# One core, dictionary replacement and a binary convolution: rounding moved to ScalarE, norms by transposes, X in halves

## The chip, the cores and the metric

The kernel runs on one core of a Trainium2 chip. The metric is the device time of one execution in microseconds (us), lower is better. The profile describes one execution on that core; its times are counted from the first instruction of the span.

## The reference

The input x is [16, 512, 64, 64] in fp32. Two residual layers follow each other, each behind a group norm of 32 groups.

```python
# layer 0
f_norm = x / jnp.linalg.norm(x, axis=1, keepdims=True)          # x here is _gn(x)
d_norm = negative_dict / jnp.linalg.norm(negative_dict, axis=1, keepdims=True)
dist = (1.0 - jnp.einsum('bchw,nc->bnhw', f_norm, d_norm)) * 0.5
index = jnp.argmin(dist, axis=1)
replace_map = (jnp.min(dist, axis=1, keepdims=True) < 0.625)
out = x * (1.0 - replace_map) + negative_dict[index] * replace_map
x = x_before + out
# layer 1, again on _gn(x); binarize is sign()
out = conv3x3_depthwise(binarize(x), binarize(w_dw))
out = batchnorm1(out)
out = conv1x1(binarize(out), binarize(w_pw))
out = batchnorm2(out)
x = x_before + out
```

So layer 0 takes, for each of the 4096 pixels of an image, the nearest of 512 dictionary rows and puts it in place of the normed pixel where it is near enough. Layer 1 is a sign, a 3x3 depthwise convolution, a sign and a 512x512 pointwise convolution.

## The kernel before

**Tiles.** The 512 channels are four chunks `k` of 128 partitions. An image is eight blocks of 512 pixels (eight rows of 64), and a block is four tiles `t` of 128 pixels. All work is written as one list of steps: a step is one tile, 32 steps are one image, 16 images are followed by one more period in which only layer 1 of the last image is left. Every engine has its own loop over the same steps, and semaphores tie them together. X holds two images in fp32, `X[:, image % 2]`; an image's layer 1 runs 8 steps and more behind its layer 0, beside layer 0 of the next image.

**Layer 0 of a block g.** ScalarE (ACT) norms chunk t of block g + 1 in step t (`norm_chunk`, L503), writes its fp16 high part (`high`, L511) and its square (`square`, L516). GpSimd (POOL) makes the fp16 low part (`low`, L394) and adds the four squares up (`add_squares`, L387) into `sq_sum`. TensorE (PE) multiplies with the dictionary in three fp16 products (`products`, L901 to L903), 12 matmuls of 512 columns a step, into `sim`. In the middle of the last step of a block, `norms` (L887) multiplies the four 128x128 parts of `sq_sum` by a column of ones, so that `misc[:, 0:4]` holds the squared norm of each pixel, with pixels on partitions. VectorE (DVE) copies these four columns (`take_norm`, L711), takes the eight largest similarities of each pixel (`top`, L716), their places (`where`, L721), and after the block's fourth step decides in `choose` (L729 to L735, four small operations on 128x4, three of which wait for one before) which pixels are replaced and which row of the DRAM `table` they need. POOL then gathers the rows by four indirect DMAs (`gather`, L427). One block later PE spreads the decision over the channels (`spread_kept`, L914, into the same `misc`) and transposes the gathered rows back (`transpose_back`, L925), DVE keeps the normed value where nothing is replaced (`keep`, L743, with `g_sel` made again by ACT in L523), and adds to X (`residual`, L751).

**Layer 1.** A unit `i` is one channel chunk of one block pair (upper and lower half of the image); there are 16 in an image, one every second step, and one every step in the last period. ACT writes the signs of the two halves as 2^-7 and 1 (`signs`, L541), POOL adds them into one plane (`pack`, L417), PE runs nine matmuls with diagonal weights (`depthwise`, L945) into `dwp[i % 2]`. The sum is an integer for the lower half plus an integer over 128 for the upper half. DVE takes them apart: `round_lower` (L758) writes the rounded sum into `lower` as bf16, `take_lower_off` (L764) subtracts it. ACT takes both signs (`mids`, L553, two steps after the unit), PE multiplies by the pointwise weights (`pointwise`, L957), DVE adds the result to X (`finish`, L773), POOL has added the bias (`add_bias`, L403). `depthwise` of unit i waits until the `mids` of unit i - 2 are done, since there are two `dwp` tiles.

**The order in a step.** On DVE: `round_lower`, `finish`, `take_lower_off`, then (last step of a block) `take_norm`, `top`, `keep`, `where`, `residual`, `choose`, one `chunk_stats` (L648) of the image after next. On ACT: signs of the next step's unit, `norm_chunk`, `mids`, `g_again`, `high`, `square`. On POOL: `gather` in the first step of a block, then `pack`, `add_squares`, `low`, `add_bias`.

**Transfers.** The SP queue issues stores of finished parts of X, loads of image q + 2 into the same place two steps later, and the stream `x_next` (256 KB each, two buffers) from which DVE takes the statistics. All in one list, so that a wait of one holds those behind it. `PARTS` says in how many parts a block's X is moved: 1 (1024 KB), or 2 for the last block of either half of an image.

## Time and profile before

| | us |
|---|---|
| median of 3 runs | 2745.17 (2742.18 to 2746.7) |
| the profiled execution | 2744.24 |
| its span | 2742.4 |

| engine | busy us | share | instructions |
|---|---|---|---|
| PE | 2656.1 | 97% | 14192 |
| DVE | 2472.9 | 90% | 5575 |
| ACT | 2101.0 | 77% | 3270 |
| POOL | 2194.0 | 80% | 2189 |

The granted TensorE clock is 0.999 of full speed over the whole span. The profiled execution lies 0.9 us under the median. A share is an average over stages: the first 45 us set up, then layer 0 of the first image runs alone until about 180 us, then both layers run together until about 2640 us, and layer 1 of the last image ends the run.

### The profile page before, as it was taken

The numbers are of one execution on the slowest core, as the hardware profiler recorded it, in microseconds if no ns is written. First come the engines' busy times: TensorE is split into PE (matmuls) and PEld (weight loads), VectorE is DVE, ScalarE is ACT, GpSimd is POOL, SyncE is SP. The second block draws the span as 40 slices with busy tenths as digits, with TensorE's granted clock in tenths as the row PEclk, the third lists the DMA queues.
The fourth block names the chain that finished last, engine by engine and source line by source line (L and its number), as shares of the span: only waits on it lengthen the run. The fifth ranks groups of instructions, "written<-read, shape, count | busy, mean of one in ns | idle before, by whom it ended". The sixth has DMA issues, their size and how long they took to land.

```text
span 2742.4 us, 45760 instructions
## 1 busy us (share of the span) xinstructions
PE 2656.1 (97%) x14192; PEld 1412.1 (51%) x14192; DVE 2472.9 (90%) x5575; ACT 2101.0 (77%) x3270; POOL 2194.0 (80%) x2189
## 2 busy tenths in 40 slices
PE   3989999999999999999999999999999999999989
PEld 1445555555555555555555555555555555555543
DVE  6998999899999999999989999999999989988877
ACT  5777787787878778787777778788787777878765
POOL 2878888788888888888888888887888888888865
PEclk9999999999999999999999999999999999999999
DMA  8344566556656555665665655665665665644334
GB/s 299 97 132 132 202 205 205 198 192 213 214 188 212 200 203 198 221 204 185 215 208 191 227 197 196 205 215 185 215 214 186 210 209 196 206 161 149 122 117 154
DMA packets 244676, 526.29 MB, mean 192 GB/s; under 512 B 22209, under 2 KB 22209, under 8 KB 244418
## 3 DMA queue, kind: packets, MB, share of 16 engines
q1 hardware_dynamic: 201792, 389.07, 39.8%
q0 software_dynamic: 40960, 134.25, 16.5%
q8 instruction: 116, 1.90, 0.3%
q14 instruction: 126, 1.03, 0.1%
q10 hardware_dynamic: 1682, 0.04, 0.0%
HBM read 389.06 MB, written 135.27 MB: 191 GB/s over the span
## 4 chain that ended last, share of the span: by engine, by line
PE 84%; DVE 6%; issue 3%; POOL 3%; DMA 2%; ACT 2%; SPq 0%; ACTq 0%; DVEq 0%; POOLq 0%
PE dwp L945 16%; PE pwp L957 15%; PE sim L901 14%; PE sim L903 14%; PE sim L902 14%; PE back L925 7%; PE misc L887 3%; DMA x_next<-in_x 2%; POOL rows L427 1%; DVE bn L648 1%; PE misc L914 1%; DVE X L773 1%; DVE X L751 1%; POOL g_lo L394 1%; DVE back L743 1%
## 5 line engine op out<-in xcount | busy, mean ns | idle before, releaser
L901 PE MATMUL sim<-dT_hi,g_hi 128*128 128x512 f16 x2048 | 776.1, 379 | 18.5 <-POOL g_lo L394 13.3
L903 PE MATMUL sim<-dT_hi,g_lo 128*128 128x512 f16 x2048 | 776.6, 379 | 0.0
L902 PE MATMUL sim<-dT_lo,g_hi 128*128 128x512 f16 x2048 | 776.5, 379 | 0.0
L516 ACT ACTIVATE sq_ring<-X,aff_q 128x512 f32<-128x512 f32 x512 | 411.9, 805 | 455.0 <-POOL sq_sum L387 455.0
L394 POOL TENSOR_TENSOR g_lo<-g_ring,g_hi 128x512 f16<-128x512 f32 x512 | 594.6, 1161 | 203.8 <-ACT g_hi L511 201.2
L427 POOL DMA_INDIRECT rows<-table,row_at x512 | 494.0, 965 | 254.3 <-DVE row_at L735 119.2
L945 PE MATMUL dwp<-plane,diag 128*128 128x512 bf16 x2304 | 547.3, 382 | 7.7 <-POOL plane L417 6.3
L716 DVE MAX8 tops<-sim 128x8 f32<-128x512 f32 x512 | 354.9, 693 | 149.4 <-PE sim L903 148.8
L957 PE MATMUL pwp<-mid,pw 128*128 128x512 fp8e4 x2048 | 483.8, 379 | 0.4 <-ACT mid L553 0.4
L503 ACT ACTIVATE g_ring<-X,aff_g 128x512 f32<-128x512 f32 x512 | 411.5, 804 | 79.0 <-POOL g_lo L394 77.3
L523 ACT ACTIVATE g_sel<-X,aff 128x512 f32<-128x512 f32 x512 | 411.1, 803 | 20.4 <-DVE back L743 20.0
L743 DVE COPY_PREDICATED back<-misc,g_sel 128x512 f32<-128x512 int32 x512 | 350.9, 685 | 15.7 <-PE back L925 7.0
L773 DVE SCALAR_TENSOR_TENSOR X<-pwp,bn_i,X 128x512 f32<-128x512 f32 x512 | 358.9, 739 | 6.5 <-PE pwp L957 4.2
L721 DVE FIND_INDEX8 top_at<-tops,sim 128x8 uint32<-128x512 f32 x512 | 353.3, 690 | 0.0
L945 PEld LDWEIGHTS dwp<-plane,diag 128*128 128x128 fp8e4 x2304 | 223.5, 97 | 234.8 <-POOL plane L417 7.8
L751 DVE SCALAR_TENSOR_TENSOR X<-back,X 128x512 f32<-128x512 f32 x512 | 343.8, 672 | 0.2
L901 PEld LDWEIGHTS sim<-dT_hi,g_hi 128*128 128x128 f16 x2048 | 213.1, 104 | 246.0 <-issue 21.6
L541 ACT ACTIVATE halves<-X,neg_mean 128x512 bf16<-128x512 f32 (+5 forms) x512 | 338.4, 709 | 0.0
L417 POOL TENSOR_TENSOR plane<-halves 128x512 bf16<-128x512 bf16 (+2 forms) x256 | 296.8, 1159 | 47.8 <-ACT halves L541 37.5
L648 DVE BATCH_NORM_STATS2 bn<-x_next 128x6 f32<-128x512 f32 x448 | 308.3, 688 | 23.8 <-DMA x_next<-in_x 23.2
L387 POOL TENSOR_TENSOR sq_sum<-sq_sum,sq_ring 128x512 f32<-128x512 f32 x256 | 325.4, 1271 | 1.1 <-ACT sq_ring L516 0.9
L903 PEld LDWEIGHTS sim<-dT_hi,g_lo 128*128 128x128 f16 x2048 | 200.0, 98 | 242.6 <-issue 1.0
(92 smaller groups left out, 3354.3 us busy)
## 6 DMA issues: line engine op xcount, KB each, us to landing
x_next<-in_x SPq DMA_DIRECT2D x448, 256.0 KB, 5.8
X<-in_x SPq DMA_DIRECT2D x96, 1024.0 KB, 6.8
out<-X SPq DMA_DIRECT2D x96, 1024.0 KB, 6.1
X<-in_x SPq DMA_DIRECT2D x64, 512.0 KB, 5.8
out<-X SPq DMA_DIRECT2D x64, 512.0 KB, 3.5
rows<-table,row_at POOLq DMA_INDIRECT x512, 5.6
rows<-in_L_conv_negative_dict SPq DMA_DIRECT2D x1, 1024.0 KB, 6.0
X<-in_L_conv_w_pw SPq DMA_DIRECT2D x1, 1024.0 KB, 8.9
```

The lines of the kernel that those rows point to most:

```text
L394: pool.tensor_tensor(g_lo[:, g % 2, k], g_ring[:, k % 2], g_hi[:, g % 2, k], ALU.subtract).then_inc(lo_ok, 1)
L427: pool.indirect_dma_start(rows[:, g % 2, t, :], None, table[:, :], bass.IndirectOffsetOnAxis(row_at[:, g % 2, t:t + 1], 0)).then_inc(gathe ...
L503: a.activation(g_ring[:, k % 2], X[:, slot(g), k, px(b)], ACT.Identity, bias=aff_g[:, slot(g), 1, k:k + 1], scale=aff_g[:, slot(g), 0, k:k ...
L516: a.activation(sq_ring[:, k % 2], X[:, slot(g), k, block_px(g)], ACT.Square, bias=aff_q[:, slot(g), 1, k:k + 1], scale=aff_q[:, slot(g), 0 ...
L523: a.activation(g_sel[:, k % 2], X[:, slot(g), k, block_px(g)], ACT.Identity, bias=aff[:, slot(g), 1, k:k + 1], scale=aff[:, slot(g), 0, k: ...
L743: v.copy_predicated(back[:], misc[:].bitcast(I32), g_sel[:, k % 2]).then_inc(sel_ok, 1)
L773: v.scalar_tensor_tensor(xv, pwp[m % 2][:], bn_i[:, 1, n:n + 1], xv, ALU.mult, ALU.add).then_inc(out_ok, 1)
L901: t_.matmul(sim[t % 2][:], g_h, dT_hi[:, k], start=(k == 0), stop=False)
L902: t_.matmul(sim[t % 2][:], g_h, dT_lo[:, k], start=False, stop=False)
L903: last = t_.matmul(sim[t % 2][:], g_l, dT_hi[:, k], start=False, stop=(k == KC - 1))
L945: last = t_.matmul(dwp[i % 2][:], diag[:, k, tap], plane[:, k, dy:dy + ROWS, dx:dx + W], start=(tap == 0), stop=(tap == 8))
L957: last = t_.matmul(pwp[m % 2][:], pw[:, k, n * P:(n + 1) * P], mid[:, u % 2, k, m // KC], start=(k == 0), stop=(k == KC - 1))
```

## The change

There are five edits. `round_lower` leaves DVE: ACT copies the depthwise sum, scaled by 2^-9, into an fp8 tile `lower`, and the conversion rounds it to a multiple of 2^-9. It stands in ACT's step behind the signs and ahead of `norm_chunk`. `take_lower_off` multiplies by -512 and adds, and stands behind `residual` in DVE's step, ahead of `choose`. `norms` transposes the four parts of `sq_sum` into all 512 columns of `misc`, and DVE sums each group of 128 columns in `take_norm`. `choose` has three operations, two of which wait. Every block of X is moved in two parts of 512 KB, and a load follows its store by three steps.

```diff
@@ -61,9 +61,10 @@
 NU = NB // 2
 HR = H // 2
 BASE = 128.0
+UNIT = 2.0 ** -9
 ROUND = 1.5 * 2 ** 23
 CS = NU * KC
-PARTS = [2 if b % NU == NU - 1 else 1 for b in range(NB)]
+PARTS = [2] * NB
 ORDER = [u + h * NU for u in range(NU) for h in range(2)]
 STEPS = NB * NT
 MEAN_AT = 7
...
@@ -163,7 +164,7 @@
 
         seam = sb("seam", [P, KC, W], BF16)
         halves = sb("halves", [P, 2, 2, ROWS + 1, W], BF16)
-        lower = sb("lower", [P, 2, BP], BF16)
+        lower = sb("lower", [P, 2, BP], FP8)
         mid = sb("mid", [P, 2, KC, 2, BP], FP8)
         dT_hi = sb("dT_hi", [P, KC, ND], FP16)
         dT_lo = sb("dT_lo", [P, KC, ND], FP16)
...
@@ -330,14 +330,14 @@
             ready = [(product_step(q, b % NU, KC * (b // NU) + (i + 1) * (KC // PARTS[b]) - 1) + 1, (q, b, i))
                      for q in range(NI) for b in ORDER for i in range(PARTS[b])]
             stores = by_step(ready)
-            loads = by_step((step + 2, (q + 2, b, i)) for step, (q, b, i) in ready if q + 2 < NI)
+            loads = by_step((step + 3, (q + 2, b, i)) for step, (q, b, i) in ready if q + 2 < NI)
 
             sp.dma_start(dict_rows, dic.rearrange("(k n) c -> n k c", n=P)).then_inc(dict_in, 16)
             sp.dma_start(pw_raw, w_pwT.rearrange("(k c) n -> c k n", c=P)).then_inc(pw_in, 16)
             for b in ORDER:
                 for i in range(PARTS[b]):
                     load(0, b, i)
-            sp.dma_start(table[1:ND + 1, :], dic).then_inc(table_in, 16)
+            sp.dma_start(table[0:ND, :], dic).then_inc(table_in, 16)
             sp.wait_ge(act_setup, KC + 2)
             for b in ORDER:
                 for i in range(PARTS[b]):
...
@@ -545,6 +544,12 @@
                         **norm)
                 ins.then_inc(sign_ok, 1)
 
+            def round_lower(q, i):
+
+                act.wait_ge(dw_ok, q * CS + i + 1)
+                a.activation(lower[:, i % 2], dwp[i % 2][:], ACT.Copy, scale=UNIT,
+                             saturate=False).then_inc(lower_ok, 1)
+
             def mids(q, i, h):
 
                 u, k = i // KC, i % KC
...
@@ -552,7 +557,7 @@
                 at_least(act, pw_ok, 2 * KC * (q * NU + u - 1))
                 a.activation(mid[:, u % 2, k, h], lower[:, i % 2] if h else dwp[i % 2][:], ACT.Sign,
                              bias=bn_b[:, 0, k:k + 1],
-                             scale=bn_i[:, 0, k:k + 1] if h else bn_upper[:, k:k + 1],
+                             scale=(bn_lower if h else bn_upper)[:, k:k + 1],
                              saturate=False).then_inc(mid_ok, 1)
 
             act.wait_ge(dve_setup, 3)
...
@@ -570,6 +575,8 @@
                 for q, i in UNITS.get(step + 1, []):
                     if i:
                         signs(q, i)
+                for q, i in UNITS.get(step - 1, []):
+                    round_lower(q, i)
                 if g + 1 < BLOCKS:
                     norm_chunk(g + 1, t)
                 for q, i in UNITS.get(step - 2, []):
...
@@ -624,6 +631,7 @@
             then(v.scalar_tensor_tensor(bn_i[:], bnv[:, 0:5:4, :], 2.0, bn_s[:], ALU.mult, ALU.mult))
             then(v.tensor_tensor(bn_m[:], bnv[:, 2:7:4, :], bn_i[:], ALU.mult))
             v.tensor_scalar(bn_upper[:], bn_i[:, 0, :], BASE, None, ALU.mult)
+            v.tensor_scalar(bn_lower[:], bn_i[:, 0, :], 1.0 / UNIT, None, ALU.mult)
             v.tensor_tensor(bn_b[:], bnv[:, 1:6:4, :], bn_m[:], ALU.subtract).then_inc(dve_setup, 1)
             dve.wait_ge(act_setup, KC + 2)
             v.memset(x_sums[:], 0.0).then_inc(dve_setup, 2)
...
@@ -708,7 +716,7 @@
 
             def take_norm(g):
                 dve.wait_ge(norm_ok, g + 1)
-                v.tensor_copy(n2[:, g % 2], misc[:, 0:NT]).then_inc(norm_used, 1)
+                v.reduce_sum(n2[:, g % 2], misc[:].rearrange("p (t c) -> p t c", t=NT), AX.X).then_inc(norm_used, 1)
 
             def top(g, t):
 
...
@@ -727,13 +735,12 @@
                 dve.wait_ge(top_used, NT * g + NT)
                 dve.wait_ge(norm_used, g + 1)
                 v.scalar_tensor_tensor(q_min[:], m, 0.0, m, ALU.min, ALU.mult).then_inc(pick, 1)
-                dve.wait_ge(pick, 4 * g + 1)
-                v.scalar_tensor_tensor(taken[:], q_min[:], Q_FACTOR, n2[:, s], ALU.mult,
-                                       ALU.is_lt).then_inc(pick, 1)
-                dve.wait_ge(pick, 4 * g + 2)
-                v.tensor_scalar(kept[:, s], taken[:], -1.0, 1.0, ALU.mult, ALU.add).then_inc(pick, 1)
-                v.scalar_tensor_tensor(row_at[:, s], top_at[:, s, :, 0], 1.0, taken[:], ALU.add,
-                                       ALU.mult).then_inc(pick, 1)
+                dve.wait_ge(pick, 3 * g + 1)
+                v.scalar_tensor_tensor(kept[:, s], q_min[:], Q_FACTOR, n2[:, s], ALU.mult,
+                                       ALU.is_ge).then_inc(pick, 1)
+                dve.wait_ge(pick, 3 * g + 2)
+                v.scalar_tensor_tensor(row_at[:, s], kept[:, s], float(ND), top_at[:, s, :, 0], ALU.mult,
+                                       ALU.max).then_inc(pick, 1)
 
             def keep(g, k):
 
...
@@ -751,18 +758,11 @@
                 v.scalar_tensor_tensor(xv, back[:], 1.0, xv, ALU.mult, ALU.add,
                                        accum_out=x_sums[:, k, g % NB:g % NB + 1]).then_inc(x1_ok, 1)
 
-            def round_lower(q, i):
-
-                dve.wait_ge(dw_ok, q * CS + i + 1)
-                at_least(dve, mid_ok, 2 * (q * CS + i - 1))
-                v.tensor_scalar(lower[:, i % 2], dwp[i % 2][:], ROUND, ROUND, ALU.add,
-                                ALU.subtract).then_inc(lower_ok, 1)
-
             def take_lower_off(q, i):
 
                 dve.wait_ge(lower_ok, q * CS + i + 1)
-                v.tensor_tensor(dwp[i % 2][:], dwp[i % 2][:], lower[:, i % 2],
-                                ALU.subtract).then_inc(upper_ok, 1)
+                v.scalar_tensor_tensor(dwp[i % 2][:], lower[:, i % 2], -1.0 / UNIT, dwp[i % 2][:], ALU.mult,
+                                       ALU.add).then_inc(upper_ok, 1)
 
             def finish(q, u, m):
 
...
@@ -814,12 +814,8 @@
                     group_spread(p + 1)
                 if after == 5:
                     group_variance(p + 1)
-                for q, i in UNITS.get(step - 1, []):
-                    round_lower(q, i)
                 for q, u, m in PRODUCTS.get(step - 1, []):
                     finish(q, u, m)
-                for q, i in UNITS.get(step - 1, []):
-                    take_lower_off(q, i)
                 if g < BLOCKS:
                     if t == NT - 1:
                         take_norm(g)
...
@@ -832,6 +828,8 @@
                     where(g, t)
                 if returned(step):
                     residual(*returned(step))
+                for q, i in UNITS.get(step - 1, []):
+                    take_lower_off(q, i)
                 if after == 3:
                     group_square(p + 1)
                     group_second(p + 1)
...
@@ -884,8 +882,8 @@
                 pe.wait_ge(acc, 3 * g + 3)
                 at_least(pe, sel_ok, KC * (g - 1))
                 for t in range(NT):
-                    last = t_.matmul(misc[:, t:t + 1], sq_sum[:, g % 2, t * P:(t + 1) * P], ones[:],
-                                     start=True, stop=True)
+                    last = t_.transpose(misc[:, t * P:(t + 1) * P], sq_sum[:, g % 2, t * P:(t + 1) * P],
+                                        ident[:])
                 last.then_inc(norm_ok, 1)
 
             def products(g, t, chunks):
...
@@ -906,7 +904,7 @@
 
             def spread_kept(g):
 
-                pe.wait_ge(pick, 4 * g + 3)
+                pe.wait_ge(pick, 3 * g + 2)
                 at_least(pe, sel_ok, KC * g)
 
                 pe.wait_ge(norm_used, min(g + 2, BLOCKS))
```

Left out are the declarations, the row of zeros that moves from the front of `table` to its end, and the counts of semaphores that follow from these edits.

## Rows read from the trace of the kernel before

**Rows 1.** The page's busy times: us, share of span, instructions.
```profile
PE 2656.1 (97%) x14192; PEld 1412.1 (51%) x14192; DVE 2472.9 (90%) x5575; ACT 2101.0 (77%) x3270; POOL 2194.0 (80%) x2189
```
**Rows 2.** The page's chain that ended last, by engine.
```profile
PE 84%; DVE 6%; issue 3%; POOL 3%; DMA 2%; ACT 2%; SPq 0%; ACTq 0%; DVEq 0%; POOLq 0%
```
**Rows 3.** Timeline of PE: start us, duration us, engine, line, operation, tiles, count.
```profile
338.64 0.95 PE L887 MATMUL misc<-ones,sq_sum 128*128 128x1 f32 x8
...
1319.08 0.60 PE L925 MATMUL back<-ident,rows 128*128 128x128 f32 x4
1319.52 0.82 PE L945 MATMUL dwp<-plane,diag 128*128 128x512 bf16 x3
...
2635.49 0.95 PE L887 MATMUL misc<-ones,sq_sum 128*128 128x1 f32 x8
2636.30 0.38 PE L901 MATMUL sim<-dT_hi,g_hi 128*128 128x512 f16 x1
```
**Rows 4.** Waits, 338 to 2635 us: waiter, whom it waited for, total, times, longest.
```profile
POOL rows L427 <- DVE row_at L735: 99.5, 102, 4.1
...
DVE bn L648 <- DMA x_next<-in_x: 23.0, 21, 3.5
...
PE misc L914 <- DVE n L711: 8.4, 10, 1.1
```
**Rows 5.** Groups of instructions: line, tiles, count, busy us, mean ns, idle before.
```profile
L716 DVE MAX8 tops<-sim 128x8 f32<-128x512 f32 x512 | 354.9, 693 | 149.4 <-PE sim L903 148.8
...
L764 DVE TENSOR_TENSOR dwp<-dwp,lower 128x512 f32<-128x512 f32 x256 | 178.9, 699 | 8.4
L758 DVE TENSOR_SCALAR lower<-dwp 128x512 bf16<-128x512 f32 x256 | 172.6, 674 | 20.0 <-PE dwp L945 19.9
...
L711 DVE COPY n<-misc 128x4 f32<-128x4 f32 x128 | 19.9, 156 | 7.4 <-PE misc L887 7.4
```
**Rows 6.** Groups of instructions of ACT that read PSUM.
```profile
L553 ACT ACTIVATE mid<-dwp,bn_b,bn_upper 128x512 fp8e4<-128x512 f32 x256 | 194.8, 761 | 15.9 <-DVE dwp L764 15.9
...
L486 ACT ACTIVATE dT_hi<-sim 128x512 f16<-128x512 f32 x4 | 2.4, 597 | 6.9 <-PE sim L864 6.9
```
**Rows 7.** Timeline of ACT in one block.
```profile
1327.32 0.81 ACT L516 ACTIVATE sq_ring<-X,aff_q 128x512 f32<-128x512 f32 x1 [3.79 <-POOL sq_sum L387]
...
1334.58 0.61 ACT L511 ACTIVATE g_hi<-g_ring 128x512 f16<-128x512 f32 x1
```
**Rows 8.** Timeline of POOL, from one block's gather to the next.
```profile
1318.57 1.02 POOL L427 DMA_INDIRECT rows<-table,row_at  x1 [0.76 <-DVE row_at L735]
...
1335.34 1.16 POOL L394 TENSOR_TENSOR g_lo<-g_ring,g_hi 128x512 f16<-128x512 f32 x1 [0.36 <-ACT g_hi L511]
...
1336.99 1.04 POOL L417 TENSOR_TENSOR plane<-halves 128x448 bf16<-128x448 bf16 x1
1338.78 1.02 POOL L427 DMA_INDIRECT rows<-table,row_at  x1 [0.75 <-DVE row_at L735]
...
2622.57 1.02 POOL L427 DMA_INDIRECT rows<-table,row_at  x1 [0.15 <-issue]
```
**Rows 9.** Timeline of DVE: the choice of the same block.
```profile
1337.47 0.57 DVE L729 SCALAR_TENSOR_TENSOR q_min<-tops 128x4 f32<-128x4 f32 x1
...
1338.35 0.16 DVE L735 SCALAR_TENSOR_TENSOR row_at<-top_at,taken 128x4 uint32<-128x4 uint32 x1
```
**Rows 10.** DMA issues of the page: count, KB each, median us to landing.
```profile
out<-X SPq DMA_DIRECT2D x96, 1024.0 KB, 6.1
...
out<-X SPq DMA_DIRECT2D x64, 512.0 KB, 3.5
```
**Rows 11.** Busy time by window: us, PE, PEld, DVE, ACT, POOL, clock, DMA share, GB/s.
```profile
120.00:180.00 60.00, 55.31 (x312) 30.26 (x312) 56.99 (x148) 42.68 (x65) 47.73 (x44) 1.00 0.46 140
```
**Rows 12.** Timeline of the last image's layer 1: PE.
```profile
2682.28 2.12 PE L945 MATMUL dwp<-plane,diag 128*128 128x512 bf16 x9 [0.39 <-ACT mid L553]
2684.87 2.12 PE L945 MATMUL dwp<-plane,diag 128*128 128x512 bf16 x9 [0.47 <-ACT mid L553]
...
2691.15 2.13 PE L945 MATMUL dwp<-plane,diag 128*128 128x512 bf16 x9
...
2694.84 2.13 PE L945 MATMUL dwp<-plane,diag 128*128 128x512 bf16 x9
```
**Rows 13.** The same stretch: ACT's last sign of a unit, DVE's rounding of the next.
```profile
2683.96 0.76 ACT L553 ACTIVATE mid<-dwp,bn_b,bn_upper 128x512 fp8e4<-128x512 f32 x1
...
2684.44 0.69 DVE L758 TENSOR_SCALAR lower<-dwp 128x512 bf16<-128x512 f32 x1 [1.09 <-PE dwp L945]
```

More of the change, by code:

```diff
@@ L173, in conv_net @@
         ident16 = sb("ident16", [P, P], BF16)
-        ones = sb("ones", [P, 1], FP32)
         group_mean = sb("group_mean", [P, P], FP32)
@@ L179, in conv_net @@
         q_min = sb("q_min", [P, NT], FP32)
-        taken = sb("taken", [P, NT], FP32)
         kept = sb("kept", [P, 2, NT], BF16)
@@ L209, in conv_net @@
         bn_upper = sb("bn_upper", [P, KC], FP32)
+        bn_lower = sb("bn_lower", [P, KC], FP32)
         bn_b = sb("bn_b", [P, 2, KC], FP32)
@@ L364, in _ @@
             pool.memset(group_mean[:], 1.0 / GROUP).then_inc(id_ok, 1)
-            pool.memset(ones[:], 1.0).then_inc(pool_setup, 1)
             pool.memset(plane[:], 0.0).then_inc(pool_setup, 1)
@@ L420, in gather @@
             def gather(g):
-                pool.wait_ge(pick, 4 * g + 4)
+                pool.wait_ge(pick, 3 * g + 3)
                 at_least(pool, back_ok, KC * (g - 1))
@@ L470, in _ @@
             act.wait_ge(zero_ok, 1)
-            act.dma_start(table[0:1, :], zero_row).then_inc(zero_in, 16)
+            act.dma_start(table[ND:ND + 1, :], zero_row).then_inc(zero_in, 16)
             act.wait_ge(dict_in, 16)
@@ L486, in _ @@
                 a.activation(dT_hi[:, k], sim[k % 2][:], ACT.Copy).then_inc(act_split, 1)
-            act.wait_ge(pool_setup, 4)
+            act.wait_ge(pool_setup, 3)
             for k in range(KC):
@@ L856, in _ @@
             t_ = nc.tensor
-            pe.wait_ge(pool_setup, 4)
+            pe.wait_ge(pool_setup, 3)
             pe.wait_ge(dve_setup, 2)
```

## The prediction, made before the changed kernel ran

> **What bounds the kernel now.** I read the page's busy times first, then the chain, then timelines. PE is busy 2656.1 of 2742.4 us [rows 1] and carries 84% of the chain [rows 2], so PE is the bound. But a busy PE could still be badly filled, so the timeline has to say whether its work is back to back. It is: the first matmul row of L887 in the 17th block stands at 338.64 and the one in the last block at 2635.49 [rows 3], 111 block periods of 20.69 us on average. Of these 111, 66 are 20.53, 28 are 20.66 (those with a small matmul of the group statistics) and 17 are longer, together by 12.4 us. The 20.53 are pure matmul work. So a microsecond taken from PE in this stretch is a microsecond gained, until another engine's round takes longer than PE's. The long periods are stalls of PE before `spread_kept`, which waits for DVE's `take_norm`; DVE was late because it waited for the stream `x_next` [rows 4].
>
> The reader is to see three stretches: setup and layer 0 of image 0 alone (to 180 us), where DVE is busy 57.0 of 60 us [rows 11]; the steady part; and the last 105 us, where layer 1 of the last image runs alone.
>
> **Norms by transposes: PE.** The old norms take 2635.49 to 2636.30, 0.81 us a block (the row's own duration includes the end of the pipeline; starts are what counts). Four fp32 transposes of the same shape stand in `transpose_back`: 1319.08 to 1319.52, 0.44 us [rows 3]. The old rows count eight matmuls where the transposes count four. Gain 0.375 us a block. About 117 of the 128 blocks have PE as their bound (all after the first ten or eleven), so 117 x 0.375 = 43.9 us. Were PE the bound everywhere it would be 48.0; if transposes of `sq_sum` cost as much as the old matmuls it would be nothing.
>
> **Norms by transposes: DVE.** `take_norm` was a copy of four columns, 156 ns, and is now a sum over 512 PSUM columns. The nearest row with the same input is `top`, 693 ns [rows 5]; I take 0.69, at least 0.53 more, and no reason allows less than the copy. Behind it on DVE are `top` and all else of the step; PE's `spread_kept` waits for it. PE runs six matmuls (1.29 us) between the norms and `spread_kept`, and semaphore, sum and semaphore come to about 0.9, so 0.35 to 0.45 us of cover are left while DVE is on time. In image 0, where DVE has little to spare [rows 11], 8 x 0.53 less 8 x 0.2 for the shorter choice is up to 2.7 us; I take +2.
>
> **Rounding from DVE to ACT.** DVE loses 256 x 674 ns = 172.6 us [rows 5] and gains 0.53 x 128 = 68 us. The new subtraction is the old shape with a scalar ahead, 699 ns then [rows 5], and I take it as unchanged. So DVE gets lighter by about 100 us. ACT gains 256 copies from PSUM. The nearest row is the copy of `sim` to fp16, 597 ns; the upper bound is the sign of `dwp` with pointer scale and bias, 761 ns [rows 6]. Two activations in a row start about 0.1 us sooner than the first ends, so a copy costs 0.50 us (0.66 at the upper bound). ACT goes from 2101 to some 2240 us of 2700. By shares, nothing. But three places need the order of work.
>
> *The ring of POOL and ACT.* POOL gathers at the start of a block (1318.57), works, and comes to the next gather at 1338.78 with 0.75 us of waiting before it [rows 8]. Its round without that wait is 20.21 - 0.75 = 19.46 us. Over the images, from 112 pairs of such gather rows of which [rows 8] has one, it is 19.18 to 19.56, on average 19.43; only the block with the mean of the image has more, by a wait for DVE. Inside the round there is a stretch where ACT runs without a gap: it starts at 1327.32 when POOL frees `sq_ring`, ends with `high` at 1334.58 + 0.61 [rows 7], and POOL waits 0.36 us for just that [rows 8]. One of the new copies stands in this stretch (behind the signs, last step of a block), the other in the part where ACT idles 3.79 us anyway. So the ring grows by 0.50 to 19.93 us (0.66: 20.09), against PE's new 20.15. What comes on top is the wait for the choice. `q_min` is 0.57 us long and ends at 1338.04, when POOL's `pack` ends at 1338.03 [rows 8, 9]: the small fp32 operation on SBUF was held while POOL ran. So the 0.75 is the rest of `choose` behind `pack`, not slack. Where POOL was late and the choice early, the wait was 0.15 (2622.57) [rows 8]. In the new kernel `take_lower_off` puts the choice 0.6 us later behind PE's similarities, one operation less brings 0.2 back. If POOL keeps its place, it waits 0.56 and the ring would be 20.49; it then falls behind PE's work, the choice finds POOL before `pack`, and the wait shrinks to 0.15, ring 20.08. POOL may fall behind by some 2 us before PE waits for it. So I expect PE's 20.15 to hold with small losses: +2 us for the whole run, ends 0 and +40 (111 x 0.36).
>
> The Trainium skill (SBUF — State Buffer, the section on the diagram of doors) has the rule to this: DVE and GpSimd share a port pair that is locked for a whole instruction, and a DVE operation with two SBUF inputs takes part in it. By that rule, the trace agrees; it would also hold the two choice operations that are left, as my 0.56 does.
>
> *The steady depthwise.* Unit i + 1 comes two steps after unit i, its `mids` two steps later on ACT, the subtraction before that on DVE. ACT comes to the copy about 2 us after the depthwise ends. Cost nothing, the cover is that distance.
>
> *The last period.* Here a unit comes every step. ACT's step is signs, copy of unit i (waits for depthwise i), then both `mids` of unit i - 1, for which depthwise i + 1 waits. Before, the `mids` did not wait for depthwise i, as the rounding stood on DVE. The new round: depthwise start to its consumer 2.16 us (2682.28 to 2684.44), copy 0.50, first sign 0.70, second 0.76 to its end, 0.15 to the next depthwise (2683.96 + 0.76 to 2684.87) [rows 12, 13]: 4.27 us. It was 2.59 in three steps without pointwise work and 3.69 in ten with it (2691.15 to 2694.84) [rows 12]. 3 x 1.68 + 10 x 0.58 = +10.8 us. Where 16 pointwise matmuls stand in a step the round is longer than 4.27 already. With the copy at 0.66, +12.9; if ACT's order hid it, 0.
>
> **The choice in three operations** saves one wait of about 0.2 us on the path to the gather; it is in the sums above.
>
> **X in halves.** The same bytes in the same rows, 160 more DMAs in all on a queue that mostly waits. A store of 1024 KB lands in 6.1 us, one of 512 KB in 3.5 [rows 10], and the late `x_next` pieces stood behind a store and a load of 1024 KB issued together. With halves at different steps and the load a step later, SP waits less for its own stores. The 12.4 us of long periods should shrink; I take 8 back, ends 12.4 and -8 (as many new ones, since every half adds a wait for `finish` ahead of a stream).
>
> The Trainium skill (DMA: Bandwidth & Descriptors, Bandwidth) speaks against it: batch to 1 MiB or more to reach three quarters of the peak. The rows have 1024 KB in 6.1 us and 512 KB in 3.5, so 15% more time per byte; the queues are not full here, and that rule would only make the rival below.
>
> **Sum** against the profiled execution, 2744.2: -43.9 (PE) - 8 (stalls) + 2 (ring) + 2 (image 0) + 10.8 (last period) = 2707.1, and 0.9 more for the median of the runs: 2708.
>
> **Rivals.** (a) *The last period hides the copy* because DVE, freed of rounding, or ACT's order gives more room than I see: 2708 - 10.8, and with all stalls gone 2693. For it: ACT is lightly used there. Against: the queue order is fixed. Chance 0.10. (b) *The ring binds*: the 0.56 stays in part, ring 20.25 to 20.55 in place of 20.15, +11 to +40 us: 2716 to 2745, middle 2725. For it: 0.07 us of room on 20.08. Against: the 0.15 of the late POOL. Chance 0.20. (c) *Halves disturb the stream*: 8 new and 8 not recovered, 2724. Against: the shorter landings. Chance 0.06. (d) *Slower*: the copy costs 0.66 and the choice keeps its place behind `pack`: ring 19.43 + 0.66 + 0.56 = 20.65, the period of before (20.69), so the steady part gains 4 us and the last period loses 12.9: 2755. It decides from a ring of 20.6 us. Chance 0.05. (e) *The transposes save nothing on PE*: 2708 + 44 = 2752. The row of `transpose_back` is the same operation, so 0.02.
>
> The forecast itself (2699 to 2716) has 0.57. The range takes in (a), most of (b) and (c): 2690 to 2731. A difference under 0.2% (5.5 us) can't be told from none. Faster by more: 0.57 + 0.10 + 0.18 + 0.06 = 0.91; within: 0.03; slower: 0.06.
>
> **What would show it.** Right: PE's rows of L887's successor 0.44 us apart from the next product, block periods of 20.15, no waits before `misc` L914; waits of POOL before the gather of 0.15 to 0.6; in the last period depthwise starts 4.3 us apart with ACT's copy waiting for PE; DVE busy about 2370, ACT about 2240. Wrong: block periods of 20.3 and more with PE waiting for `g_lo` or `plane` (ring), or for `x_next` through DVE (halves); a sum on DVE far over 0.7 us; a copy on ACT over 0.66.

## The result and the profile after

The changed kernel takes 2724.16 us (median of 4 runs, 2722.63 to 2727.17), the kernel before 2745.41 us beside it. The ratio is 0.9934, with a 95% interval of 0.9916 to 0.9951. It is faster, as the sign of the forecast had it, but by 18 us (the ratio) to 21 us (the two medians) and not by 37. The time lies inside the range.

The page of the changed kernel: busy times, the chain by engine, and the transfers (count, KB each, median us to landing).

```profile
span 2722.3 us, 44549 instructions
...
PE 2618.1 (96%) x13680; PEld 1353.0 (50%) x13680; DVE 2379.4 (87%) x5192; ACT 2219.5 (82%) x3526; POOL 2191.9 (81%) x2188
...
PE 74%; DVE 8%; POOL 6%; ACT 5%; issue 5%; DMA 1%; ACTq 0%; POOLq 0%; DVEq 0%; SPq 0%
...
out<-X SPq DMA_DIRECT2D x256, 512.0 KB, 3.8
x_next<-in_x SPq DMA_DIRECT2D x448, 256.0 KB, 4.5
```

PE lost 38 us of work and 20.1 us of span. Its share of the chain fell from 84% [rows 2] to 74%: the chain that ended last now runs more often through the other engines. What that costs in time the block periods below have to say. The busy times of DVE and ACT moved as worked out (2370 and 2240 were expected).

The groups of the changed operations: line, tiles, count, busy us, mean ns, idle before.

```profile
L764 DVE SCALAR_TENSOR_TENSOR dwp<-lower,dwp 128x512 f32<-128x512 fp8e4 x256 | 176.8, 691 | 8.4 <-ACT lower L550 8.4
L550 ACT ACTIVATE lower<-dwp 128x512 fp8e4<-128x512 f32 x256 | 148.3, 579 | 29.8 <-PE dwp L943 29.8
L719 DVE TENSOR_REDUCE n<-misc 128x4 f32<-128x512 f32 x128 | 88.2, 689 | 82.1 <-PE misc L885 81.9
```

Each single price was right: the copy on ACT 579 ns (597 was the nearest row), the sum on DVE 689 ns (693), the subtraction 691 (699).

The timeline of PE shows the norms of the 17th and of the last block, the answer to [rows 3].

```profile
338.54 0.60 PE L885 MATMUL misc<-ident,sq_sum 128*128 128x128 f32 x4
338.98 0.38 PE L899 MATMUL sim<-dT_hi,g_hi 128*128 128x512 f16 x1
...
2603.50 0.60 PE L885 MATMUL misc<-ident,sq_sum 128*128 128x128 f32 x4
2603.94 0.38 PE L899 MATMUL sim<-dT_hi,g_hi 128*128 128x512 f16 x1
```

A norm takes 0.44 us, where it took 0.81. By these rows the span falls into four parts (us of the profiled executions; the first part ends where the first norms start):

| part | before | after | difference | forecast |
|---|---|---|---|---|
| to the first norms | 63.0 | 62.0 | -1.0 | 0 |
| 16 blocks | 275.6 | 276.5 | +0.9 | -0.3 |
| 111 blocks | 2296.8 | 2265.0 | -31.8 | -47.6 |
| rest (last period) | 106.9 | 118.8 | +11.9 | +10.8 |

(Forecast: 117 x 0.375 split into 111 and 6 blocks, the stalls and the ring with the 111, image 0 with the 16.) So 15.8 us are missing in the 111 blocks. Over the 13 images from the 17th block on, the mean period of each of an image's eight blocks is:

| block of the image | 1 | 2 | 3 | 4 | 5 | 6 | 7 | 8 |
|---|---|---|---|---|---|---|---|---|
| before | 20.61 | 20.75 | 20.56 | 20.74 | 21.23 | 20.61 | 20.55 | 20.52 |
| after | 20.15 | 20.32 | 20.29 | 20.32 | 20.29 | 20.93 | 20.54 | 20.15 |

The base is 20.15, as forecast, 20.29 where a small statistics matmul is in. The old stall in the fifth block is gone. A new one is in the sixth (0.78 x 13 = 10 us) and the seventh (0.39 x 13 = 5 us), and the last image's last four intervals are 21.36, 21.29, 21.16 and 21.14 (4.4 us over 20.15 together). PE does not wait for the same engine in these places: before the transposes back for DVE's `residual` in the sixth block (7.2 us in the 13 images), but for POOL in the seventh and in the last image. There it looks like this:

```profile
2567.96 0.38 PE L899 MATMUL sim<-dT_hi,g_hi 128*128 128x512 f16 x1 [0.52 <-POOL g_lo L393]
```

The waits from 338 to 2635 us, the answer to [rows 4]:

```profile
POOL rows L426 <- DVE row_at L742: 50.9, 55, 7.3
PEld back L923 <- DVE X L758: 21.3, 30, 1.6
...
PE back L923 <- DVE X L758: 9.4, 15, 1.1
...
DVE bn L656 <- DMA x_next<-in_x: 8.3, 11, 1.2
...
PE sim L899 <- POOL g_lo L393: 4.1, 11, 0.7
```

DVE waits 8.3 us for the stream in place of 23.0. PE no longer waits before `misc`; it waits before the transposes back (`back`), for DVE's `residual`, which has no row in that window before.

### The profile page after: what moved, and what is told of

Same layout as the page of the kernel before. It is cut to its first block, busy times and chain, and to the rows that moved or that the text cites. A ratio compares the mean times of both kernels' runs of the same rounds, so it can differ in the third digit from the quotient of the medians.

```text
span 2722.3 us, 44549 instructions
## 1 busy us (share of the span) xinstructions
PE 2618.1 (96%) x13680; PEld 1353.0 (50%) x13680; DVE 2379.4 (87%) x5192; ACT 2219.5 (82%) x3526; POOL 2191.9 (81%) x2188
## 4 chain that ended last, share of the span: by engine, by line
PE 74%; DVE 8%; POOL 6%; ACT 5%; issue 5%; DMA 1%; ACTq 0%; POOLq 0%; DVEq 0%; SPq 0%
PE dwp L943 16%; PE pwp L955 13%; PE sim L899 12%; PE sim L901 12%; PE sim L900 12%; PE back L923 6%; POOL rows L426 2%; PE misc L885 2%; POOL g_lo L393 2%; ACT g_ring L502 1%; DVE back L750 1%; DVE X L758 1%; DVE bn L656 1%; ACT mid L558 1%; POOL sq_sum L386 1%
## 5 line engine op out<-in xcount | busy, mean ns | idle before, releaser
L750 DVE COPY_PREDICATED back<-misc,g_sel 128x512 f32<-128x512 int32 x512 | 351.0, 686 | 20.1 <-PE back L923 11.8
L899 PEld LDWEIGHTS sim<-dT_hi,g_hi 128*128 128x128 f16 x2048 | 202.6, 99 | 255.6 <-issue 32.7
L416 POOL TENSOR_TENSOR plane<-halves 128x512 bf16<-128x512 bf16 (+2 forms) x256 | 296.4, 1158 | 32.6 <-ACT halves L540 22.2
L923 PE MATMUL back<-ident,rows 128*128 128x128 f32 x2048 | 310.3, 274 | 11.8 <-DVE X L758 11.8
```

What stands on the lines that cost most here:

```text
L750: v.copy_predicated(back[:], misc[:].bitcast(I32), g_sel[:, k % 2]).then_inc(sel_ok, 1)
L899: t_.matmul(sim[t % 2][:], g_h, dT_hi[:, k], start=(k == 0), stop=False)
L923: last = t_.transpose(back[:, t * P:(t + 1) * P], rows[:, g % 2, t, k * P:(k + 1) * P], ident[:])
```

## The experiments

Each time is the median beside runs of the kernel before on the same chip (2741 to 2743 us there); the ratio is to that kernel. The changed kernel's 2724.16 stands beside 2745.41, so a difference to it of a few us is certain only where the block periods show it too.

### Transposes alone

```diff
 # kernel before
-    last = t_.matmul(misc[:, t:t + 1], sq_sum[...], ones[:], start=True, stop=True)
+    last = t_.transpose(misc[:, t * P:(t + 1) * P], sq_sum[...], ident[:])
...
-    v.tensor_copy(n2[:, g % 2], misc[:, 0:NT])
+    v.reduce_sum(n2[:, g % 2], misc[:].rearrange("p (t c) -> p t c", t=NT), AX.X)
```

> The kernel before with the norms by transposes and the sum over 512 columns as its only edit. Theory (PE is the bound, a norm saves 0.375 us): block periods of 20.15 us, 2745 less 44 = 2701 us, stalls of the stream as before. Rival (VectorE's order decides): VectorE still rounds, subtracts and now sums ahead of the fourth tile's maximum, so it comes 0.1 to 0.4 us too late for the spreading of the choice in every block and the gain is 10 to 30 us: 2715 to 2735 us, with PE waiting before the misc matmuls of the spread.

2735.65 us, ratio 0.9976 (0.9966 to 0.9985). The edit that takes 48 us of work from PE gives 7 us. Its waits from 338 to 2600 us:

```profile
PEld misc L914 <- issue: 65.0, 91, 2.5
...
PE misc L914 <- DVE n L711: 28.8, 34, 2.0
...
DVE bn L648 <- DMA x_next<-in_x: 20.2, 18, 2.8
```

This is the rival's mechanism: with the rounding still on DVE, the sum comes too late for the spread of the choice, and all but 1.7 us of the waits of PE's matmuls stand there. But it is not so in every block, as the rival had it. The blocks' periods are 20.20, 20.55, 20.41, 21.21, 21.49, 20.17, 20.73 and 20.26: most is lost in the fourth and fifth block, where the stream is late, and the first and sixth are as short as forecast. The forecast had a norm's 0.375 us as gained wherever PE was the bound; alone it is not.

### Halves alone

```diff
 # kernel before
-PARTS = [2 if b % NU == NU - 1 else 1 for b in range(NB)]
+PARTS = [2] * NB
...
-            loads = by_step((step + 2, (q + 2, b, i)) for step, (q, b, i) in ready if q + 2 < NI)
+            loads = by_step((step + 3, (q + 2, b, i)) for step, (q, b, i) in ready if q + 2 < NI)
```

> The kernel before with X in halves and loads three steps behind as its only edit. Theory (the stalls of blocks 4 and 5 of an image come from x_next pieces behind 1024 KB transfers): waits for x_next fall from 23 us to under 10 and most of the 12.4 us of long periods come back: 2735 us. Rival (they come from VectorE's own work there, the stream only adds): waits fall, the time stays within 3 us of 2745.

2734.22 us, ratio 0.9968 (0.9955 to 0.998). The fifth block falls from 21.23 to 20.66, the waits for the stream to 4.2 us. The issues of `x_next`, first the kernel before, then this run:

```profile
x_next<-in_x SPq DMA_DIRECT2D x448, 256.0 KB, 5.8
```

```profile
x_next<-in_x SPq DMA_DIRECT2D x448, 256.0 KB, 4.5
```

The theory holds: the stalls of before were late stream pieces. Whether the smaller parts or the load one step later brings the pieces sooner no run separates, as both were always edited together. The Trainium skill (DMA: Bandwidth & Descriptors, Bandwidth) has the rule to batch transfers to 1 MiB or more for 75% of the peak or better. The rows agree that a byte costs less in the large ones (6.1 us for 1024 KB, 3.5 for 512 [rows 10]), and the time goes the other way: what counts here is when a 256 KB piece lands.

### The changed kernel with the rounding back on DVE

```diff
 # ScalarE's step
-                for q, i in UNITS.get(step - 1, []):
-                    round_lower(q, i)
...
 # VectorE's step, with the old operations and lower in bf16
+                for q, i in UNITS.get(step - 1, []):
+                    round_lower(q, i)
                 for q, u, m in PRODUCTS.get(step - 1, []):
                     finish(q, u, m)
+                for q, i in UNITS.get(step - 1, []):
+                    take_lower_off(q, i)
...
-                for q, i in UNITS.get(step - 1, []):
-                    take_lower_off(q, i)
```

> The changed kernel with rounding and subtraction back on VectorE at their old places; transposes, halves and the shorter choice stay. Theory (the copy on ScalarE costs 12 us in the last period and 4 us in the last image's blocks, the late choice some more): last stretch after the last norms 107 us in place of 118.8, the last image's blocks 20.2 to 20.7 in place of 21.2, 2705 us. Rival (VectorE has no room for both): PE waits before the spread in most blocks, 2720 us or more.

2712.03 us, ratio 0.9888 (0.9871 to 0.9904): 12 us faster than the full change. The rest after the last norms is 105.4 us in place of 118.8, and the 111 blocks take 2265.7 in place of 2265.0. So in the steady part the move of the rounding gives and takes the same. PE's matmuls wait before `misc` (14.2 us up to 2600) instead of before `back`; by blocks, the fifth rises from 20.29 to 20.93 and the sixth falls from 20.93 to 20.15. All that the move costs in the end is the last period. And the transposes and the halves, 7 and 9 us alone, are worth 31 together (with the shorter choice, which was not measured alone): the halves take most of the late stream away (3.6 us of waits up to 2600), and then DVE's sum is late less often.

The sixth block says where the changed kernel's stall there comes from. DVE in its last step, first in this run, then in the changed kernel:

```profile
602.73 0.67 DVE L757 TENSOR_SCALAR lower<-dwp 128x512 bf16<-128x512 f32 x1
603.44 0.70 DVE L763 TENSOR_TENSOR dwp<-dwp,lower 128x512 f32<-128x512 f32 x1
604.04 0.68 DVE L711 TENSOR_REDUCE n<-misc 128x4 f32<-128x512 f32 x1
605.08 0.70 DVE L716 MAX8 tops<-sim 128x8 f32<-128x512 f32 x1 [0.35 <-PE sim L902]
```

```profile
603.56 0.69 DVE L719 TENSOR_REDUCE n<-misc 128x4 f32<-128x512 f32 x1 [0.72 <-PE misc L885]
604.86 0.70 DVE L724 MAX8 tops<-sim 128x8 f32<-128x512 f32 x1 [0.60 <-PE sim L901]
```

In this run DVE rounds and subtracts mostly while it would otherwise wait for PE, and the work of the step, larger by the rounding, does not hold PE up. In the changed kernel it waits 0.72 and 0.60 us and has the subtraction still to do, behind `residual`.

### The copy made twice

```diff
                 act.wait_ge(dw_ok, q * CS + i + 1)
+                a.activation(spare[:, i % 2], dwp[i % 2][:], ACT.Copy, scale=UNIT, saturate=False)
                 a.activation(lower[:, i % 2], dwp[i % 2][:], ACT.Copy, scale=UNIT,
                              saturate=False).then_inc(lower_ok, 1)
```

> The changed kernel with the copy made twice on ScalarE, the first into a tile that nobody reads. Theory (the ring of GpSimd and ScalarE is 19.93 + 0.15 us, just under PE's 20.15): the ring grows by 0.5 to about 20.45 + 0.15, the periods of blocks to 20.5 to 20.6, the last period by 0.5 in each of 13 steps: 2724 + 45 + 7 = 2775 us. Rival (the ring has slack that I don't see): only the last period grows, 2732 us.

2777.33 us, ratio 1.0126 (1.0109 to 1.0143). The ring of POOL and ACT (gather to gather, less the wait before the gather, mean of 110) is 19.94 us in the changed kernel and 20.42 here. It is then the bound: the wait before most gathers is 0.15 and the periods of the first and last block of an image are 20.56 and 20.51. The ring was worked out rightly, 19.93 + 0.15 against 20.15, and a half microsecond more on ACT costs 53 us. For most blocks POOL was not in the way; its room was about 0.07 us.

### The choice first

```diff
                 if returned(step):
                     residual(*returned(step))
+                if g < BLOCKS and t == NT - 1:
+                    choose(g)
                 for q, i in UNITS.get(step - 1, []):
                     take_lower_off(q, i)
...
-                if g < BLOCKS and t == NT - 1:
-                    choose(g)
```

> The changed kernel with the choice ahead of the subtraction and of the chain of small norm operations in VectorE's step. Theory (a late choice delays the gather, and so GpSimd's ring, in the sixth block of an image): the period of 20.9 to 21.0 there and the long one behind it fall to 20.3, 2724 - 14 = 2710 us. Rival (VectorE's total in that step delays the next transposes back, wherever the choice stands): GpSimd's waits before the gather fall, the period of 20.95 stays, 2722 us.

2719.67 us, ratio 0.9917 (0.99 to 0.9933). The seventh block falls from 20.54 to 20.15, the sixth stays at 20.92. So the late choice cost the seventh block (4.5 us by the medians, 5 by the periods), and for the sixth the rival's signs came: DVE itself is late there. The timeline of DVE in the changed kernel's step that has the norm chain shows it:

```profile
606.90 0.67 DVE L758 SCALAR_TENSOR_TENSOR X<-back,X 128x512 f32<-128x512 f32 x1
...
607.50 0.69 DVE L764 SCALAR_TENSOR_TENSOR dwp<-lower,dwp 128x512 f32<-128x512 fp8e4 x1
608.10 0.17 DVE L689 RECIPROCAL quot<-root 128x4 f32<-128x4 f32 x1
...
609.07 1.00 DVE L705 TENSOR_SCALAR aff<-dev 128x4 f32<-128x4 f32 x1
...
610.85 0.17 DVE L742 SCALAR_TENSOR_TENSOR row_at<-kept,top_at 128x4 uint32<-128x4 bf16 x1
610.93 0.69 DVE L656 BATCH_NORM_STATS2 bn<-x_next 128x6 f32<-128x512 f32 x1
611.53 1.39 DVE L773 SCALAR_TENSOR_TENSOR X<-pwp,bn_i,X 128x512 f32<-128x512 f32 x2
```

and PE's wait that follows:

```profile
615.45 0.66 PE L923 MATMUL back<-ident,rows 128*128 128x128 f32 x4 [0.62 <-DVE X L758]
```

It is the order more than the total, though: with the rounding back on DVE the step holds more work and PE does not wait. Two things stand between this `residual` and the next here and not there: the subtraction (0.60 us from start to start) and one small operation that takes 1.00 in place of 0.17 (`aff<-dev`). With the choice first the chain takes 1.5 us and not 2.4, but another small operation is the long one:

```profile
607.24 1.01 DVE L742 SCALAR_TENSOR_TENSOR row_at<-kept,top_at 128x4 uint32<-128x4 bf16 x1
```

So the sixth block keeps its length in either order. What each of the two costs was not measured apart; the subtraction back ahead of the sum, with the copy on ACT, was not run.

### The norm chain two steps later

```diff
-                if after == 7:
+                if after == 9:
```

> The changed kernel with the chain of seven small norm operations two steps later, in a step without choice, sum and subtraction. Theory (late choice) and rival (VectorE's total) both expect the period of 20.95 in the sixth block to go: 2712 us. If it stays, neither holds.

2771.27 us, ratio 1.0109 (1.0092 to 1.0125), and the sixth block takes 22.83, the seventh 21.45. Neither theory had it. The reason is on DVE and POOL. First DVE, the chain in its new step, then POOL at the same time:

```profile
629.84 0.71 DVE L693 TENSOR_TENSOR quot<-var,quot 128x4 f32<-128x4 f32 x1
630.58 1.08 DVE L697 TENSOR_TENSOR std<-quot,root 128x4 f32<-128x4 f32 x1
...
631.91 0.85 DVE L705 TENSOR_SCALAR aff<-dev 128x4 f32<-128x4 f32 x1
632.80 1.20 DVE L709 SCALAR_TENSOR_TENSOR aff<-gm,aff 128x4 f32<-128x4 f32 x1
```

```profile
629.26 1.27 POOL L386 TENSOR_TENSOR sq_sum<-sq_sum,sq_ring 128x512 f32<-128x512 f32 x1
630.49 1.16 POOL L393 TENSOR_TENSOR g_lo<-g_ring,g_hi 128x512 f16<-128x512 f32 x1
631.62 1.12 POOL L402 TENSOR_SCALAR X<-X,bn_b 128x1024 f32<-128x1024 f32 x1
632.72 1.26 POOL L386 TENSOR_TENSOR sq_sum<-sq_ring 128x512 f32<-128x512 f32 x1
```

Four small operations of DVE end where a POOL operation ends: 630.55 with 630.53, 631.66 with 631.65, 632.76 with 632.74, 634.00 with 633.98. An operation on 128x4 that takes 0.16 to 0.2 us alone takes up to 1.2, and a chain of them that waits one for the other meets a new POOL operation each time. The two reciprocals between them are not held (0.17 and 0.18 us). The chain takes 4.8 us here on average of 15 images, 2.4 in the changed kernel, 1.55 before. The Trainium skill (SBUF — State Buffer, SBUF: two separate sides) has the rule of a port pair that one of DVE and GpSimd holds for a whole instruction, which on DVE's side concerns operations with two SBUF inputs and those in a two-port mode. By that rule the trace agrees for the three held operations with two inputs and for the reciprocals with one; `aff<-dev` has one input and is held, and in which mode it ran no run here shows.

Not all of the loss is the chain itself. In 8 of the 13 seventh blocks the granted clock lies in part on the lower of its two levels (1.2 GHz), behind a wait of PE of up to 2.6 us; they take 21.87 us on average, the five others 20.77.

### The norm chain one step later

```diff
-                if after == 7:
+                if after == 8:
```

> The changed kernel with the chain of eight small norm operations one step later: in the first step of a block, while GpSimd issues its gathers. Two steps later the chain took 4.5 us on VectorE in place of 1.6, as each of its operations waited for a GpSimd operation to end. Theory (the period of 20.93 in the sixth block comes from these small operations standing where GpSimd runs, and from the choice behind them): beside the gathers they take 0.2 us each, the sixth block falls to 20.2 to 20.3 and the seventh from 20.54 to 20.15, 2724 - 15 = 2709 us. Rival (it is VectorE's total in whatever step has the chain): the stall moves one block on, 2722 us or more.

2723.02 us, ratio 0.9936 (0.9918 to 0.9955): the rival, no gain. The sixth block falls to 20.36, but the seventh rises to 20.83, and the chain takes 2.9 us. It starts late in the step, where the gathers are nearly out and POOL's tensor operations follow.

### The bias of the last but one image

```diff
-    return step + (0 if q == NI - 1 else 2 if q == NI - 2 or step % NT == 0 else 3)
+    return step + (0 if q == NI - 1 else 2 if (q == NI - 2 and i >= CS - KC) or step % NT == 0 else 3)
```

> The changed kernel with the bias of the last but one image's first three block pairs at the steps that the other images use. Theory (in the last image that bias, 1.1 us on GpSimd, stands inside its ring, which is 20.9 to 21.15 there and binds since the copy came): the last four full blocks fall from 21.2 to 20.2-20.3, 2720 us. Rival (something else slows these blocks): 2724 us.

2719.07 us, ratio 0.9921 (0.9904 to 0.9938). The last four intervals fall to 20.15. In the changed kernel the ring is 20.86 to 21.15 there, now 19.65 to 19.92. Before the change it was 20.40 to 20.67 there, about PE's 20.53, so it cost little; the copy put 0.5 on it and the transposes took 0.375 from PE. The theory holds; by these periods it is worth 4.4 us.

### In the last image, the signs ahead of the copy

```diff
                 for q, i in UNITS.get(step - 1, []):
-                    round_lower(q, i)
+                    if q < NI - 1:
+                        round_lower(q, i)
...
                     mids(q, i, 1)
                     mids(q, i, 0)
+                for q, i in UNITS.get(step - 1, []):
+                    if q == NI - 1:
+                        round_lower(q, i)
```

> The changed kernel where ScalarE, for the last image only, takes the signs of the unit before ahead of the copy that waits for PE. Theory (the signs queued behind that copy hold the next depthwise): starts of the last depthwise groups 3.7 us apart again and 2.6 to 3.1 where there is no pointwise work, 2724 - 9 = 2715 us. Rival (the extra hop from VectorE to ScalarE and back costs it): 2724 us.

2713.51 us, ratio 0.9897 (0.9881 to 0.9914), 10.7 us faster than the changed kernel. PE in the last period, first the changed kernel, then this one:

```profile
2682.87 2.12 PE L943 MATMUL dwp<-plane,diag 128*128 128x512 bf16 x9 [0.42 <-ACT mid L558]
2687.14 2.12 PE L943 MATMUL dwp<-plane,diag 128*128 128x512 bf16 x9 [0.42 <-ACT mid L558]
```

```profile
2686.14 2.13 PE L947 MATMUL dwp<-plane,diag 128*128 128x512 bf16 x9
2689.83 2.13 PE L947 MATMUL dwp<-plane,diag 128*128 128x512 bf16 x9
```

And ACT in the changed kernel, where the copy waits and both signs stand behind it:

```profile
2685.03 0.60 ACT L550 ACTIVATE lower<-dwp 128x512 fp8e4<-128x512 f32 x1 [1.19 <-PE dwp L943]
2685.52 0.80 ACT L558 ACTIVATE mid<-lower,bn_b,bn_lower 128x512 fp8e4<-128x512 fp8e4 x1
2686.22 0.77 ACT L558 ACTIVATE mid<-dwp,bn_b,bn_upper 128x512 fp8e4<-128x512 f32 x1
```

The starts are 4.27 us apart, as worked out ahead, and 3.69 with the signs first. It is the order, and hardly the extra hop: that is left in the two steps without pointwise work, which take 3.07 us in place of 2.59 before, 1 us together.

### Four orders together, and three

```diff
 # choice first, bias, signs first as above, and in the run of four
-                if after == 7:
+                if after == 8:
```

> The changed kernel with four orders changed together: choice ahead of the subtraction, the norm chain beside the gathers, the bias of the last but one image at the usual steps, and in the last image the signs ahead of the copy that waits. If the costs are those of four separate places they add up: 2724 - 15 (chain and choice) - 4 (bias) - 11 (last period) = 2694 us. If they share a cause, 2700 to 2706 us.

2746.65 us, ratio 1.0012 (1.0001 to 1.0023): all gain gone. The sixth block takes 24.29 us. The choice first lets POOL start its gathers sooner, so the chain one step later now lies wholly beside POOL's tensor operations and takes 5.1 us. PE waits up to 3.2 us for the `residual` behind it, and in 9 of the 13 images its granted clock then falls to the lower level for a part of the block. Such sixth blocks take 24.76 us on average, the four others 23.23, so some 14 us of the loss come by way of the clock. One of the nine (us, PE, PEld, DVE, ACT, POOL, clock, DMA share, GB/s):

```profile
625.00:629.00 4.00, 3.54 (x11) 1.84 (x12) 4.00 (x8) 2.96 (x5) 0.81 (x1) 0.57 0.06 23
```

> The changed kernel with three orders changed: choice ahead of the subtraction, the bias of the last but one image at the usual steps, and in the last image the signs ahead of the copy that waits. The norm chain stays in its step. Theory (three separate costs, and the chain beside GpSimd's tensor work spoilt the run of four): 2724 - 4.5 (choice) - 5 (bias) - 10.7 (last period) = 2704 us, chain 1.5 us long, sixth block still 20.9. Rival (they hang together, as the choice first makes GpSimd earlier and so changes what the others meet): 2712 us or more.

With the chain back in its old step: 2701.16 us, ratio 0.9852 (0.9835 to 0.9868), 23 us under the changed kernel and the fastest of all. The chain is 1.5 us, the sixth block still 20.86, the rest after the last norms 104.5 us. The sum of the three single gains was 20.3 us. So they add up, to within the few us that such differences are certain to, and are separate costs.

### Parts undone in the changed kernel

```diff
 # first run: norms by matmuls with ones, take_norm a copy of 4 columns, as before
 # second run: PARTS and loads as before
-PARTS = [2] * NB
+PARTS = [2 if b % NU == NU - 1 else 1 for b in range(NB)]
```

> The changed kernel with the norms by matmuls with ones and the copy of four columns again; halves, the copy on ScalarE and the shorter choice stay. Theory (with PE's work at 20.53 a block the ring has room and VectorE's late steps are covered): periods 20.53 to 20.66 throughout, halves as in the run with halves alone (2734 us) and 12 us more in the last period: 2747 us, so the transposes are worth 23 us here. Rival (the transposes are worth their full 44 us): 2768 us.

2759.44 us, ratio 1.0058 (1.0042 to 1.0075). The transposes are worth 35 us inside the change, 31.6 of them in the 111 blocks (2296.6 against 2265.0), where 41.6 were booked. The estimate of 2747 missed: the sixth block is 21.22 and the last image 21.28 to 21.16 here too, which the halves alone do not have, so these two losses come with the copy and the late subtraction whatever PE's norms cost; and the rest after the last norms is 123 us. The windows of that stretch, changed kernel first, then this one (us, PE, PEld, DVE, ACT, POOL, clock, DMA share, GB/s):

```profile
2660.00:2710.00 50.00, 45.76 (x195) 18.54 (x195) 23.68 (x34) 33.64 (x54) 23.85 (x32) 0.97 0.29 107
```

```profile
2693.00:2747.00 54.00, 48.07 (x199) 18.89 (x196) 24.14 (x35) 35.09 (x56) 25.77 (x34) 0.91 0.26 98
```

> The changed kernel with X moved as before, six of eight blocks of an image whole and loads two steps behind. Theory (late x_next pieces hold VectorE, which now has less room before the spread of the choice): waits for x_next back to 20 us and more, 2724 + 9 = 2733 us. Rival (VectorE, freed of the rounding, covers them): 2726 us.

2742.92 us, ratio 1.0002 (0.9991 to 1.0013): without the halves nothing is gained at all, twice what the theory had. DVE's waits for the stream up to 2600 us are 55.6 us, and the fourth and fifth block take 20.99 and 20.89.

## Why the prediction was right and wrong

**PE's saving per norm, and the prices of the new operations** were right (0.44 us; 579, 689 and 691 ns), and so was the base period of 20.15. The shorter choice was not: it has one operation less, but two waits as before, and ends 0.08 us sooner (`q_min` to `row_at` 0.39 from start to start, 0.47 before), not 0.2. Where the choice stands behind `pack`, the wait before the gather is 0.69, not 0.56. **That each such microsecond is gained** was wrong as a rule: alone the transposes give 7 us. Inside the change 35 of the 43.9 arrive. I had weighed the cover of DVE's sum for one block on time (0.35 to 0.45 us), not for a block with a late stream piece.

**The last period** was right: 4.27 us a unit by the working and in the trace, +10.8 against +11.9. One interval of the changed kernel is 5.37 us long, 1.1 over the others, and the granted clock in it is 0.68 on average:

```profile
2660.41:2665.78 5.37, 5.37 (x17) 2.09 (x18) 0.73 (x1) 3.51 (x6) 2.54 (x3) 0.68 0.00 0
```

That is as much as the last period takes over the forecast.

**The ring** was right in size (19.93; measured 19.94, and 20.42 with a second copy) and its wait before the gather nearly (0.15 to 0.5 in most blocks). But the term "+2 us for the whole run" is the step that failed, and with it a wait that the prediction put at nothing: PE's for DVE's `residual` behind the late subtraction. I took the ring as one number per image, 19.18 to 19.56 in all blocks but one, and left out two places. In the last image the bias stands inside the ring, and the trace of before had rings of 20.40 to 20.67 there; adding the 0.5 would have given 20.9 to 21.2 and 4 us. And in the sixth block of an image DVE's step holds the sum, the late subtraction, the chain and the choice; I had put the choice 0.6 us later, but not asked who waits for the `residual` of the next steps. Measured, these are 10 us in the sixth block (DVE late), 5 in the seventh (the choice late, so the gather late, and POOL with it) and 4 in the last image (the ring itself). The stalls of before did come back (fifth block 21.23 to 20.29), so the 12.4 us were gained and some 22 new ones lost: 41.6 + 12.4 - 22.2 are the 31.8 measured.

**The halves** were the largest misjudgement in worth: booked as 8 us, they give 9 alone and 19 inside the change.

**The rivals.** The ring as the bound (b) came true in the last image, and in the seventh block behind a late choice; not as it was priced, in all 111 blocks by a wait of 0.56. That the measured time lies by the middle of (b), 2725, and of (c), 2724, is chance: 10 of the 16 us that are missing in the 111 blocks come from the wait for `residual`, which is in no rival. That halves disturb the stream (c) and that the transposes save nothing (e) are refuted. Rival (d) did not come: the copy cost 0.50 and the wait behind `pack` shrank. Of the last period (a), the hidden copy was not there, but can be had by an order. What stays open is how to get the last 0.7 us of the sixth block back with the copy on ACT: moving the chain did not do it, and the subtraction ahead of the sum was not tried.

## What to carry to other kernels

When the bound engine loses work, look for the block with the least room on each other engine, not at the average block: one step, in which DVE first waited for PE and then had the moved work left to do, cost most here. Two edits can be worth little alone and much together (7 and 9 us, then 31), since the first uses up the slack that the second gives back. And an operation put on a queue ahead of others brings its wait along for all of them: the same copy costs 11 us in the last period or about 1, by its place among two signs.

## What was unexpected on the hardware

Small DVE operations with all operands in SBUF can end with the POOL operation beside them, 0.7 to 1.2 us in place of 0.16 to 0.2, though reciprocals did not; a chain of eight took 1.5 us in one step and 5.1 in another.

The granted clock fell for short stretches, and where it fell, PE had stood still for part of the time before. In the last period, where PE now waits in every round of 4.27 us, its mean was 0.97 over 2660 to 2710 us in the changed kernel and 0.91 over 2693 to 2747 in the run with the old norms, that is, part of the time on the lower of its two levels (1.2 GHz). That is most of the 4.4 us by which the latter's last period is longer. The kernel before has such a place too, early in its last period, behind 4 us in which PE is busy for 1.43:

```profile
2646.00:2650.00 4.00, 1.43 (x8) 0.72 (x8) 3.01 (x7) 2.50 (x4) 3.91 (x6) 1.00 0.86 314
2650.00:2654.00 4.00, 4.00 (x17) 2.22 (x16) 1.23 (x2) 0.54 (x1) 2.78 (x5) 0.57 0.00 0
```

So an order that makes PE wait can cost more than that wait, as in the run of four orders.
